# Starting the large SBUF tensors of an eight-core transformer block at multiples of 512 bytes

## The chip, the cores and the metric

One Trainium2 chip, all eight of its cores. Every core runs the same program on its own share of the tokens and there is no traffic between cores. The time is the device time in microseconds of the slowest core, as a median over executions. Each core has TensorE (PE; its loads of stationary operands are listed apart as PEld), VectorE (DVE), ScalarE (ACT), GpSimd (POOL) and SyncE (SP), and an on-chip memory, SBUF, of 128 partitions. A tensor of shape [128, a, b] takes one partition for each index of its first axis, and its a times b values lie in a row in that partition. The question of this document is at which byte of the partition such rows begin.

## What is computed

Half a feed-forward net, an attention and half a feed-forward net again, each behind a layer norm and each added to the residual:

```python
def _L0_attn_ref(x, Wq, bq, Wk, bk, Wv, bv, Wo, bo):
    q = jnp.einsum('bsd,ed->bse', x, Wq) + bq        # k and v likewise
    qk = jnp.einsum('bsd,btd->bst', q, k)
    theta = BASE_THETA + K_DOP * jax.nn.sigmoid(qk) + K_NOR * jnp.tanh(qk) + K_SERO * jax.nn.relu(qk)
    attn = jax.nn.softmax(theta, axis=-1)            # constants 0.5, 0.2, 0.15, 0.1
    out = jnp.einsum('bst,btd->bsd', attn, v)
    return jnp.einsum('bsd,ed->bse', out, Wo) + bo

def _L0_ffn_ref(x, k0, k1, k2, s0, s1, s2):          # kernels k are booleans, read as +1 and -1
    h = jnp.concatenate([x, -x], axis=-1)            # 128 -> 256
    h = jax.nn.relu(s0 * conn_dense(k0, h)) * 2      # -> 512
    h = jax.nn.relu(s1 * conn_dense(k1, h)) * 2      # -> 512
    return s2 * conn_dense(k2, h)                    # -> 128

x = x + 0.5 * ffn(layernorm(x))
x = x + attn(layernorm(x))
x = x + 0.5 * ffn(layernorm(x))
```

x is (4, 1024, 128) in float32. Core 2b + h has the 512 queries of half h of batch entry b; it runs the first net for all 1024 tokens of the entry, since the attention needs their keys and values, and the rest for its own 512.

## The kernel before

The program is written by hand, engine by engine, with a semaphore for each kind of step; the order of the steps on each engine stands in lists at the top of the file and in the bodies of the engine blocks. No scheduler and no pool moves anything. Every tensor in SBUF has a place of its own for the whole run, in the order in which the `sb(...)` calls stand, each at the next multiple of 32 bytes.

Tokens go through in units of 256 (`PAIR`): units 0 to 3 in the first net, units 4 and 5 in the second. `layer_0`, `layer_1` and `layer_2` are made of steps that `run_steps` issues (line 1017): one matmul takes a 128 by 128 block of weights `w0`, `w1` or `w2` as the stationary operand and 256 columns of `xn_t`, `h1` or `h2` as the moving one (the profile writes the moving operand first: `bank<-h,w`). These are float32r tensors, and each value is kept as a high and a low part, so that every product is made twice. `scores` (also line 1017) moves 512 columns of `key_t` past a block of `query_t`. `attend` (line 1083) multiplies the exponentials `p_t` with `value`, whose rows are 130 columns: 128 values and 2 columns of ones, which give the denominator. `p_t` and `value` are plain float32, and one such product shows up as two matmuls. Transposes (lines 985, 1053, 1058, 1078) move the identity `ident` past the tile that is to be turned. `centred_weights` (line 996) moves `k0_u8`, one byte for each value and four bytes from one value to the next, past `centre` in bfloat16. `keep_warm` (line 1089) multiplies zeros ahead of the first real work.

ACT writes the high parts from PSUM (line 411 for `h1` and `h2`), DVE the low parts (line 656), and DVE the terms of theta (lines 705, 710, 715) and the residuals (lines 667, 674). The input comes by DMA from the queues of SP and ACT, the output goes by two DMAs from `x_sb` at the end.

Where the tensors lie in the program before, as bytes from the start of a partition, with the remainder by 512:

```
x_sb      16512  128      w1     29408  224      xn_t   54944  160      terms   149216  224
k0_u8     20608  128      w2     37600  224      h1     63136  160      tanh_h  165600  224
w_raw     24192  128      ident  43296  288      h2     95904  160      tanh_f  181984  224
w0        27360  224      w_val  42784  288      key_t 128672  160      p_t     198368  224
centre    43808  288      xn     50848  160      value 140960  160      query_t 145120  224
```

The remainders by 64 are 0 for `x_sb`, `k0_u8` and `w_raw` and 32 for all the others in this list. A row of `value` is 520 bytes, so its eight rows begin at 0 and at 8 past a multiple of 16 by turns.

Of the kernel before, what the change touches and what calls it, by code (L numbers as in the profile page):

```python
# [7 lines left out]
F32 = mybir.dt.float32  # L8
F32R = mybir.dt.float32r
BF16 = mybir.dt.bfloat16  # L10
FP8 = mybir.dt.float8e4
U8 = mybir.dt.uint8

P = 128
EPS = 1e-5
K_SIGMOID, K_TANH, K_RELU = 0.2, 0.15, 0.1
HI, LO = 0, 1
START, DONE = 1, 2
# [75 lines left out]
def macaron_kernel(nc, x, w, b, bo, k0, k1, k2, s, out):  # L94
    CHUNKS, CH, D = x.shape
    F1, F2 = k0.shape[1], k1.shape[1]
    assert CHUNKS == 2 and D == P and tuple(k0.shape) == (2 * D, F1) and tuple(k2.shape) == (F2, D)
    NJ = CH // P
    T1, T2 = F1 // P, F2 // P
    assert NJ == 4 and T1 == 4 and T2 == 4  # L100
    VW = D + 2
    PAIR = 2 * P


# [7 lines left out]
    TILES = [range(2 * u, 2 * u + 2) for u in (0, 1, 2, 3, 0, 1)]  # L112

    with ExitStack() as ctx:
        def sb(name, shape, dt=F32):
            return ctx.enter_context(nc.sbuf_tensor(name, shape, dt))

        def sem(name):
            return ctx.enter_context(nc.semaphore(name))

        x_sb = sb("x_sb", [P, 2 * NJ, D])
        k0_u8 = sb("k0_u8", [P, 2, F1], U8)
        k1_u8 = sb("k1_u8", [P, T1, F2], U8)
        k2_u8 = sb("k2_u8", [P, T2, D], U8)
        w_raw = sb("w_raw", [P, 4, D])
        b_col = sb("b_col", [P, 3, 1])
        s_row = sb("s_row", [1, 3])
        ones_row = sb("ones_row", [1, P])
        s_col = sb("s_col", [P, 3])
        bo_wide = sb("bo_wide", [P, D])  # L130

        w0 = sb("w0", [P, T1, P], F32R)
        w1 = sb("w1", [P, T1, T2, P], F32R)
        w2 = sb("w2", [P, T2, D], F32R)
        w_sum = sb("w_sum", [P, 3, 1])
        w_shift = sb("w_shift", [P, 3, 1])
        w_bias = sb("w_bias", [P, 3, D])
        wo_t = sb("wo_t", [P, D])
        w_query = sb("w_query", [P, 2, D], F32R)
        w_val = sb("w_val", [P, D])  # L140
        ident = sb("ident", [P, P])
        centre = sb("centre", [P, 2, P], BF16)
        zeros = sb("zeros", [P, P], BF16)
        eps_mhalf = sb("eps_mhalf", [P, 2, NJ])
        half_sign = sb("half_sign", [P, 2])
        mag = sb("mag", [P, 3])
        ffn_scale = sb("ffn_scale", [P, 1])
        ffn_t = sb("ffn_t", [P, 5, PAIR])

        stats = sb("stats", [P, 3, 2 * NJ, 6])  # L150
        mean_var = sb("mean_var", [P, 3, 2 * NJ, 2])
        rstd = sb("rstd", [P, 2, 2 * NJ])
        token_scale = sb("token_scale", [P, 3, 2, 2 * NJ])
        xn = sb("xn", [P, 2 * NJ, D])

        xn_t = sb("xn_t", [P, 4, 2, PAIR], F32R)
        h1 = sb("h1", [P, 4, 2, T1, PAIR], F32R)
        h2 = sb("h2", [P, 4, 2, T2, PAIR], F32R)

        key_t = sb("key_t", [P, 2, 2, CH], F32R)  # L160
        key_f = sb("key_f", [P, 4, PAIR])
        value = sb("value", [P, 2 * NJ, VW])
        query_t = sb("query_t", [P, 2, CH], F32R)
        terms = sb("terms", [P, 2, NJ, CH])
        tanh_h = sb("tanh_h", [P, 2, NJ, CH])
        tanh_f = sb("tanh_f", [P, 2, NJ, CH])
        p_t = sb("p_t", [P, 2, NJ, CH])
        row_max = sb("row_max", [P, 2, NJ])
        max_step = sb("max_step", [P, NJ])
        half_0_scale = sb("half_0_scale", [P, NJ])  # L170
        half_0_out = sb("half_0_out", [P, NJ, VW])
        both_out = sb("both_out", [P, NJ, D])
        den = sb("den", [P, NJ])
        rden = sb("rden", [P, NJ])

# [90 lines left out]
        def key_cols(g):  # L266
            return slice(g % 2 * PAIR, (g % 2 + 1) * PAIR)

# [21 lines left out]
        def att_ps(h, j):  # L290
            return bank[ATT_BANK[h][j]][:, 0:VW]

# [18 lines left out]
        def _(pool):  # L311
            def constants():
# [7 lines left out]
                                        channel_multiplier=1).then_inc(centre_done, 1)  # L320
                nc.gpsimd.memset(eps_mhalf[:, 0, :], EPS).then_inc(const_step, 1)
                nc.gpsimd.memset(eps_mhalf[:, 1, :], -0.5).then_inc(const_step, 1)
                nc.gpsimd.memset(value[:, :, D:VW], 1.0).then_inc(ones_done, 1)
                pool.wait_ge(const_step, 4)
# [654 lines left out]
        def _(pe):  # L979
# [101 lines left out]
            def attend(h, j):  # L1081
                for t in range(NJ):
                    last = nc.tensor.matmul(att_ps(h, j), p_t[:, h, j, t * P:(t + 1) * P],  # L1083
                                            value[:, h * NJ + t, :], start=(t == 0), stop=(t == NJ - 1))
                last.then_inc(attends_ps, 1)

            def keep_warm(n, b_):
# [185 lines left out]
            scores(1, 2, [(1, 0, 0)])  # L1273
            pe.wait_ge(tanh_full_done, nth(TANH_FULL, 0, 2))
            attend(0, 1)
            scores(1, 3, [(0, 1, 0), (1, 0, DONE)])
            scores(1, 2, [(0, 1, DONE)])
            pe.wait_ge(exps_done, nth(EXPS, 0, 0))
            pe.wait_ge(theta_done, nth(THETA, 0, 2))
            transpose_theta(0, 2)  # L1280
            pe.wait_ge(half_0_saved, nth(SAVES, 1))
            attend(0, 0)
            values(3, 1)
            pe.wait_ge(exps_done, nth(EXPS, 0, 2))
            attend(0, 2)
            pe.wait_ge(theta_done, nth(THETA, 1, 0))
            pe.wait_ge(value_done, nth(VALUE_OUT, 3))
# [112 lines left out]
```

## Time and profile before

| | |
|---|---|
| time, median of 2 executions | 73.31 us (73.08 and 73.53) |
| the profiled execution, its own time | 72.9 us |
| its span on the slowest core (core 7), first to last instruction | 70.6 us |
| spans of the eight cores | 69.0 to 70.6 us |
| PE busy on core 7 | 66.1 us, 94% of the span |
| DVE, ACT, POOL busy | 54.1, 37.6, 13.5 us |

The time is 2.3 us longer than the span: what lies ahead of the first and behind the last instruction. Matmuls overlap in the pipeline, so the mean duration of one (some 280 ns) says little; how fast PE goes is read from a row of matmuls in a run, by the time from the start of the first to the start of the last, divided by their number less one. The granted clock of PE stands as 1.0 on nearly all cores, 1.0 being 2.4 GHz.

### The profile page before, as it was taken

The page shows a single profiled execution, that of the slowest core. Times are in us where ns is not written, and L with a number is a line of the kernel's source. Part 1 is how long each engine was busy: PE and PEld are TensorE (multiplying, and loading weights), DVE is VectorE, ACT ScalarE, POOL GpSimd, SP SyncE. Part 2 cuts the span into 40 slices and gives each one's busy share as a digit, 9 for nine tenths or more (in the row PEclk, how much of TensorE's full clock was granted, in tenths as well). Part 3 has the DMA queues.
Part 4 walks back from the last instruction along what each step waited for, and adds up shares of the span by engine and source line. Part 5 has one row for each costly group of instructions (what it writes and reads, how often), then busy time and mean ns, then how long its engine had stood idle before and what let it go on. Part 6 is the DMA issues. An engine that isn't in the chain of part 4 may idle for free.

```text
span 70.6 us, 1375 instructions; the slowest of 8 cores (69.0 to 70.6 us)
## 1 busy us (share of the span) xinstructions
PE 66.1 (94%) x506; PEld 61.7 (87%) x506; DVE 54.1 (77%) x164; ACT 37.6 (53%) x85; POOL 13.5 (19%) x43
## 2 busy tenths in 40 slices
PE   4999999999999999999998899979999999999950
PEld 4968999999999999998885679967899999999940
DVE  1049759964767679999999999899999966591660
ACT  0722547433553560298378969977785803914400
POOL 5403000389800013540040000000000000282000
PEclk9999999999999999999999999999999999999999
DMA  0767700000000000000000000000000000000003
GB/s 0 232 97 212 194 8 0 9 0 0 0 0 0 0 5 9 0 0 0 0 5 0 0 0 0 0 0 9 0 0 0 0 0 0 0 9 0 0 15 134
DMA packets 2248, 1.66 MB, mean 23 GB/s; under 512 B 322, under 2 KB 2114, under 8 KB 2242
## 3 DMA queue, kind: packets, MB, share of 16 engines
q1 hardware_dynamic: 1826, 1.31, 7.1%
q10 hardware_dynamic: 416, 0.26, 1.2%
q8 instruction: 4, 0.07, 0.4%
q14 instruction: 2, 0.02, 0.1%
HBM read 1.31 MB, written 0.26 MB: 22 GB/s over the span
## 4 chain that ended last, share of the span: by engine, by line
PE 80%; DVE 12%; ACT 2%; issue 2%
PE bank L1017 56%; PE bank L1083 6%; PE bank L1078 4%; PE bank L1089 4%; PE bank L985 3%; DVE terms L705 3%; DVE terms L715 2%; PE bank L1058 2%; DVE x_sb L667 2%; PE bank L996 1%; PE bank L1053 1%; DVE terms L710 1%; DVE xn L690 1%; ACT p_t L447 1%; DVE x_sb L674 1%
## 5 line engine op out<-in xcount | busy, mean ns | idle before, releaser
L1017 PE MATMUL bank<-h,w 128*128 128x256 f32 x232 | 31.8, 285 | 0.0
L1017 PEld LDWEIGHTS bank<-h,w 128*128 128x128 f32 x232 | 28.9, 189 | 0.2
L656 DVE SCALAR_TENSOR_TENSOR h<-bank,h 128x512 fp32r<-128x512 f32 x24 | 15.9, 685 | 6.5 <-ACT h L411 6.5
L411 ACT ACTIVATE h<-bank 128x512 fp32r<-128x512 f32 x24 | 13.7, 598 | 9.3 <-PE bank L1017 8.5
L1017 PE MATMUL bank<-xn_t,w 128*128 128x256 f32 x48 | 9.4, 327 | 0.0
L1083 PE MATMUL bank<-value,p_t 128*128 128x130 f32 x64 | 8.6, 277 | 0.1
L1017 PE MATMUL bank<-key_t,query_t 128*128 128x512 f32 x24 | 8.3, 434 | 0.2 <-ACT key_t L424 0.2
L1083 PEld LDWEIGHTS bank<-value,p_t 128*128 128x128 f32 x64 | 7.9, 191 | 0.4 <-ACT p_t L447 0.3
L1017 PEld LDWEIGHTS bank<-xn_t,w 128*128 128x128 f32 x48 | 7.9, 226 | 0.1
L344 POOL TENSOR_TENSOR token_scale<-mean_var,eps_mhalf 128x2 f32<-128x2 f32 x6 | 1.2, 195 | 31.2 <-DVE mean_var L685 31.2
L680 DVE BATCH_NORM_STATS2 stats<-x_sb 128x6 f32<-128x128 f32 x20 | 4.8, 281 | 2.7 <-DMA x_sb<-x_dram 2.7
L406 ACT ACTIVATE xn_t<-bank 128x256 fp32r<-128x256 f32 x6 | 2.3, 384 | 7.9 <-PE bank L985 7.9
L710 DVE SCALAR_TENSOR_TENSOR terms<-terms,row_max,tanh_h 128x512 f32<-128x512 f32 x8 | 5.9, 746 | 0.0
L447 ACT ACTIVATE p_t<-bank 128x512 f32<-128x512 f32 x8 | 4.9, 609 | 1.6 <-PE bank L1078 1.6
L715 DVE SCALAR_TENSOR_TENSOR terms<-tanh_f,terms 128x512 f32<-128x512 f32 x8 | 5.4, 685 | 0.0
L1078 PE MATMUL bank<-ident,terms 128*128 128x128 f32 x32 | 4.9, 277 | 0.4 <-DVE terms L715 0.4
L443 ACT ACTIVATE tanh_f<-bank 128x512 f32<-128x512 f32 x8 | 4.7, 603 | 0.7 <-DVE terms L705 0.7
L1017 PEld LDWEIGHTS bank<-key_t,query_t 128*128 128x128 f32 x24 | 4.1, 189 | 1.1 <-ACT key_t L424 0.6
L1078 PEld LDWEIGHTS bank<-ident,terms 128*128 128x128 f32 x32 | 3.7, 140 | 1.4 <-DVE terms L715 1.0
L439 ACT ACTIVATE tanh_h<-bank 128x512 f32<-128x512 f32 x8 | 4.6, 618 | 0.1
L347 POOL TENSOR_TENSOR token_scale<-token_scale,eps_mhalf 128x2 f32<-128x2 f32 x6 | 4.2, 706 | 0.5
L1089 PE MATMUL bank<-zeros 128*128 128x128 bf16 x27 | 3.3, 313 | 1.0 <-DVE zeros L608 1.0
(81 smaller groups left out, 79.2 us busy)
## 6 DMA issues: line engine op xcount, KB each, us to landing
k_u<-k_dram ACTq DMA_DIRECT2D x2, 128.0 KB, 3.0
x_sb<-x_dram SPq DMA_DIRECT2D x2, 128.0 KB, 3.1
x_sb<-x_dram SPq DMA_DIRECT2D x1, 256.0 KB, 5.6
w_raw<-w_dram SPq DMA_DIRECT2D x1, 256.0 KB, 5.9
out_dram<-x_sb SPq DMA_DIRECT2D x2, 128.0 KB, 1.7
k_u<-k_dram SPq DMA_DIRECT2D x1, 128.0 KB, 5.2
k_u<-k_dram SPq DMA_DIRECT2D x1, 64.0 KB, 5.3
bo_wide<-bo_dram SPq DMA_DIRECT2D x1, 64.0 KB, 5.1
```

The costliest lines, as they stand in the source:

```text
L411: nc.scalar.activation(out_ap, z, ACT.Relu).then_inc(done, 1)
L439: nc.scalar.activation(tanh_h[:, h, j, :], score_ps(h, j), ACT.Tanh, scale=0.5).then_inc(tanh_half_done, 1)
L443: nc.scalar.activation(tanh_f[:, h, j, :], score_ps(h, j), ACT.Tanh).then_inc(tanh_full_done, 1)
L447: nc.scalar.activation(p_t[:, h, j, :], theta_ps(h, j), ACT.Exp, scale=K_RELU).then_inc(exps_done, 1)
L656: nc.vector.scalar_tensor_tensor(out_ap, z, 0.0, high.bitcast(F32), ALU.max, ALU.subtract).then_inc(done, 1)
L680: last = nc.vector.bn_stats(stats[:, ln, j, :], x_sb[:, j, :])
L710: nc.vector.scalar_tensor_tensor(terms[:, h, j, :], terms[:, h, j, :], row_max[:, h, j:j + 1], tanh_h[:, h, j, :], ALU.subtract, ALU.add). ...
L715: nc.vector.scalar_tensor_tensor(terms[:, h, j, :], tanh_f[:, h, j, :], K_TANH / (K_SIGMOID / 2), terms[:, h, j, :], ALU.mult, ALU.add).th ...
L1017: last = nc.tensor.matmul(out_ap, lhs, rhs, start=(n == 0 and bool(at & START)), stop=(n == len(made) - 1 and bool(at & DONE)), skip_group ...
L1078: last = nc.tensor.transpose(theta_ps(h, j)[:, cols], terms[:, h, j, cols], ident[:])
L1083: last = nc.tensor.matmul(att_ps(h, j), p_t[:, h, j, t * P:(t + 1) * P], value[:, h * NJ + t, :], start=(t == 0), stop=(t == NJ - 1))
L1089: nc.tensor.matmul(bank[b_][:, 0:P], zeros[:], zeros[:], start=True, stop=True)
```

## The change

Each large tensor is asked for at a multiple of 512 bytes; the small ones (biases, statistics, scales) and `bo_wide` stay at multiples of 32. The eight rows of `value` are allocated 160 columns wide (640 bytes) instead of 130, of which `attend` reads the first 130. The rows of `half_0_out` stay 130 wide. No step is added, taken away or moved: on every engine the same instructions stand in the same order with the same waits. In the built program every tensor of the list above then begins at remainder 0 by 512 (`x_sb` at 16896, `h1` at 64512, `value` at 142336, and so on).

```diff
+LINE = 512
...
     VW = D + 2
+    VS = D + 32
...
-        def sb(name, shape, dt=F32):
-            return ctx.enter_context(nc.sbuf_tensor(name, shape, dt))
+        def sb(name, shape, dt=F32, align=32):
+            return ctx.enter_context(nc.sbuf_tensor(name, shape, dt, align_bytes=align))
...
-        x_sb = sb("x_sb", [P, 2 * NJ, D])
-        k0_u8 = sb("k0_u8", [P, 2, F1], U8)
+        x_sb = sb("x_sb", [P, 2 * NJ, D], align=LINE)
+        k0_u8 = sb("k0_u8", [P, 2, F1], U8, align=LINE)
...
-        h1 = sb("h1", [P, 4, 2, T1, PAIR], F32R)
-        h2 = sb("h2", [P, 4, 2, T2, PAIR], F32R)
+        h1 = sb("h1", [P, 4, 2, T1, PAIR], F32R, align=LINE)
+        h2 = sb("h2", [P, 4, 2, T2, PAIR], F32R, align=LINE)
...
-        value = sb("value", [P, 2 * NJ, VW])
+        value = sb("value", [P, 2 * NJ, VS], align=LINE)
...
                     last = nc.tensor.matmul(att_ps(h, j), p_t[:, h, j, t * P:(t + 1) * P],
-                                            value[:, h * NJ + t, :], start=(t == 0), stop=(t == NJ - 1))
+                                            value[:, h * NJ + t, 0:VW], start=(t == 0), stop=(t == NJ - 1))
```

The lines left out give `align=LINE` in the same way to `k1_u8`, `k2_u8`, `w_raw`, `w0`, `w1`, `w2`, `w_bias`, `wo_t`, `w_query`, `w_val`, `ident`, `centre`, `zeros`, `ffn_t`, `xn`, `xn_t`, `key_t`, `key_f`, `query_t`, `terms`, `tanh_h`, `tanh_f`, `p_t`, `half_0_out` and `both_out`.

## Rows read from the trace of the kernel before

**Rows 1.** The cores: span and mean granted clock.

```profile
core 1: 69.0 us, clock 1.000
...
core 6: 69.3 us, clock 1.000
core 7: 70.6 us, clock 1.000
```

**Rows 2.** The page, core 7: busy time of each engine, and the chain's shares.

```profile
PE 66.1 (94%) x506; PEld 61.7 (87%) x506; DVE 54.1 (77%) x164; ACT 37.6 (53%) x85; POOL 13.5 (19%) x43
...
PE 80%; DVE 12%; ACT 2%; issue 2%
```

**Rows 3.** The chain of core 7 in order of time: start, length, what.

```profile
11.66 12.26 PE bank L1017 x104
...
40.66 1.43 PE bank L1017 x6
...
50.63 0.90 PE bank L1083 x8
51.53 0.44 PE bank L1078 x4
...
67.89 0.58 DVE x_sb L674 x2
```

**Rows 4.** Timeline of PE, core 7: start, us, what.

```profile
4.86 1.03 PE L996 MATMUL bank<-k_u,centre 128*128 128x256 fp8e4 x4
...
6.90 2.71 PE L1017 MATMUL bank<-xn_t,w 128*128 128x256 f32 x12
9.45 0.38 PE L985 MATMUL bank<-ident,x_sb 128*128 128x128 f32 x2
...
15.50 5.58 PE L1017 MATMUL bank<-h,w 128*128 128x256 f32 x46
```

**Rows 5.** Timeline of PE, core 1, its first 8 us.

```profile
4.47 0.63 PE L996 MATMUL bank<-k_u,centre 128*128 128x256 fp8e4 x4
...
5.91 2.04 PE L1017 MATMUL bank<-xn_t,w 128*128 128x256 f32 x12
7.79 0.38 PE L985 MATMUL bank<-ident,x_sb 128*128 128x128 f32 x2
```

**Rows 6.** Timeline of PE, core 6, the first net's second layer.

```profile
14.43 5.38 PE L1017 MATMUL bank<-h,w 128*128 128x256 f32 x46
```

**Rows 7.** Groups by line, core 7, PE: count, busy us, mean ns.

```profile
L1017 PE MATMUL bank<-h,w 128*128 128x256 f32 x232 | 31.8, 285 | 0.0
L1017 PE MATMUL bank<-xn_t,w 128*128 128x256 f32 x48 | 9.4, 327 | 0.0
L1083 PE MATMUL bank<-value,p_t 128*128 128x130 f32 x64 | 8.6, 277 | 0.1
...
L1017 PE MATMUL bank<-key_t,w_query 128*128 128x256 f32 x6 | 1.5, 282 | 0.0
```

**Rows 8.** Groups by line, core 7, loads of the stationary operand in transposes.

```profile
L1058 PEld LDWEIGHTS bank<-ident,xn 128*128 128x128 f32 x8 | 0.9, 141 | 0.7 <-DVE xn L690 0.6
...
L1003 PEld LDWEIGHTS bank<-ident,w_raw 128*128 128x128 f32 x1 | 0.1, 141 | 0.0
```

**Rows 9.** Groups by line, core 7, DVE and ACT.

```profile
L656 DVE SCALAR_TENSOR_TENSOR h<-bank,h 128x512 fp32r<-128x512 f32 x24 | 15.9, 685 | 6.5 <-ACT h L411 6.5
...
L715 DVE SCALAR_TENSOR_TENSOR terms<-tanh_f,terms 128x512 f32<-128x512 f32 x8 | 5.4, 685 | 0.0
...
L428 ACT ACTIVATE key_f<-bank 128x256 f32<-128x256 f32 x4 | 1.5, 380 | 0.1
L435 ACT ACTIVATE value<-bank 128x256 f32<-128x256 f32 x4 | 1.4, 410 | 0.0
```

**Rows 10.** The DMA view, core 7: queue, packets, MB, share; issues, us to landing.

```profile
q1 hardware_dynamic: 1826, 1.31, 7.1%
...
out_dram<-x_sb SPq DMA_DIRECT2D x2, 128.0 KB, 1.7
```

More of the change, by code:

```diff
@@ L114, in macaron_kernel @@
     with ExitStack() as ctx:
-        def sb(name, shape, dt=F32):
-            return ctx.enter_context(nc.sbuf_tensor(name, shape, dt))
+        def sb(name, shape, dt=F32, align=32):
+            return ctx.enter_context(nc.sbuf_tensor(name, shape, dt, align_bytes=align))
         def sem(name):
             return ctx.enter_context(nc.semaphore(name))
-        x_sb = sb("x_sb", [P, 2 * NJ, D])
-        k0_u8 = sb("k0_u8", [P, 2, F1], U8)
-        k1_u8 = sb("k1_u8", [P, T1, F2], U8)
-        k2_u8 = sb("k2_u8", [P, T2, D], U8)
-        w_raw = sb("w_raw", [P, 4, D])
+        x_sb = sb("x_sb", [P, 2 * NJ, D], align=LINE)
+        k0_u8 = sb("k0_u8", [P, 2, F1], U8, align=LINE)
+        k1_u8 = sb("k1_u8", [P, T1, F2], U8, align=LINE)
+        k2_u8 = sb("k2_u8", [P, T2, D], U8, align=LINE)
+        w_raw = sb("w_raw", [P, 4, D], align=LINE)
         b_col = sb("b_col", [P, 3, 1])
@@ L130, in macaron_kernel @@
         bo_wide = sb("bo_wide", [P, D])
-        w0 = sb("w0", [P, T1, P], F32R)
-        w1 = sb("w1", [P, T1, T2, P], F32R)
-        w2 = sb("w2", [P, T2, D], F32R)
+        w0 = sb("w0", [P, T1, P], F32R, align=LINE)
+        w1 = sb("w1", [P, T1, T2, P], F32R, align=LINE)
+        w2 = sb("w2", [P, T2, D], F32R, align=LINE)
         w_sum = sb("w_sum", [P, 3, 1])
         w_shift = sb("w_shift", [P, 3, 1])
[L137 to L143, printed above, removed]
+        w_bias = sb("w_bias", [P, 3, D], align=LINE)
+        wo_t = sb("wo_t", [P, D], align=LINE)
+        w_query = sb("w_query", [P, 2, D], F32R, align=LINE)
+        w_val = sb("w_val", [P, D], align=LINE)
+        ident = sb("ident", [P, P], align=LINE)
+        centre = sb("centre", [P, 2, P], BF16, align=LINE)
+        zeros = sb("zeros", [P, P], BF16, align=LINE)
         eps_mhalf = sb("eps_mhalf", [P, 2, NJ])
@@ L147, in macaron_kernel @@
         ffn_scale = sb("ffn_scale", [P, 1])
-        ffn_t = sb("ffn_t", [P, 5, PAIR])
+        ffn_t = sb("ffn_t", [P, 5, PAIR], align=LINE)
         stats = sb("stats", [P, 3, 2 * NJ, 6])
@@ L153, in macaron_kernel @@
         token_scale = sb("token_scale", [P, 3, 2, 2 * NJ])
-        xn = sb("xn", [P, 2 * NJ, D])
-        xn_t = sb("xn_t", [P, 4, 2, PAIR], F32R)
-        h1 = sb("h1", [P, 4, 2, T1, PAIR], F32R)
-        h2 = sb("h2", [P, 4, 2, T2, PAIR], F32R)
-        key_t = sb("key_t", [P, 2, 2, CH], F32R)
-        key_f = sb("key_f", [P, 4, PAIR])
-        value = sb("value", [P, 2 * NJ, VW])
[L163 to L167, printed above, removed]
+        xn = sb("xn", [P, 2 * NJ, D], align=LINE)
+        xn_t = sb("xn_t", [P, 4, 2, PAIR], F32R, align=LINE)
+        h1 = sb("h1", [P, 4, 2, T1, PAIR], F32R, align=LINE)
+        h2 = sb("h2", [P, 4, 2, T2, PAIR], F32R, align=LINE)
+        key_t = sb("key_t", [P, 2, 2, CH], F32R, align=LINE)
+        key_f = sb("key_f", [P, 4, PAIR], align=LINE)
+        value = sb("value", [P, 2 * NJ, VS], align=LINE)
+        query_t = sb("query_t", [P, 2, CH], F32R, align=LINE)
+        terms = sb("terms", [P, 2, NJ, CH], align=LINE)
+        tanh_h = sb("tanh_h", [P, 2, NJ, CH], align=LINE)
+        tanh_f = sb("tanh_f", [P, 2, NJ, CH], align=LINE)
+        p_t = sb("p_t", [P, 2, NJ, CH], align=LINE)
         row_max = sb("row_max", [P, 2, NJ])
@@ L170, in macaron_kernel @@
         half_0_scale = sb("half_0_scale", [P, NJ])
-        half_0_out = sb("half_0_out", [P, NJ, VW])
-        both_out = sb("both_out", [P, NJ, D])
+        half_0_out = sb("half_0_out", [P, NJ, VW], align=LINE)
+        both_out = sb("both_out", [P, NJ, D], align=LINE)
         den = sb("den", [P, NJ])
```

## The prediction

> **What bounds the kernel now.** I read the chain of work that ended last first, then the timeline of PE, then the groups by line. PE is busy for 66.1 of 70.6 us, and 80% of the chain is PE, 12% DVE and 2% ACT [rows 2]. So an edit that moves no instruction can gain or lose in three ways only: each matmul starts sooner or later behind the one before it, the steps of DVE and ACT on the chain take more or less, or a transfer lands at another time.
>
> How fast PE goes must come from runs of like matmuls. On core 7 the chain has 104 of 256 columns in 12.26 us, that is 118 ns each [rows 3]; the longest run of one form, 46 in 5.58 us, gives (5.58 - 0.28) / 45 = 118 ns, 0.28 us being one matmul's own length [rows 4]. At 2.4 GHz, one column a cycle, 256 columns would take 107 ns. The same 46 matmuls on core 6 take 5.38 us, 113 ns each [rows 6]. Program, addresses and granted clock are the same on both cores [rows 1]; only the moment at which the run begins differs. So there are two paces, 113 and 118 ns, and both lie above the 107 ns of the columns. That gap is all that a better place in memory could earn on PE.
>
> **The change part by part.** The instruction lists of all five engines are the same before and after, so no DMA is moved past another and no wait is new. What is left is four sorts of access.
>
> *Matmuls with 256 and 512 columns.* 232 + 48 + 6 = 286 matmuls have 256 columns [rows 7]; some 12 of them, on core 7, ran at half pace (6.90 to 9.45 us, 0.21 us each [rows 4]), which leaves 274. If the new starts took away the whole gap: 274 x (118 - 107) = 3.0 us; from the faster pace it would be 274 x (113 - 107) = 1.6 us. The 512-column ones run at 1.43 / 6 = 0.238 us [rows 3] against 0.213 us for their columns, so 24 x 0.025 = 0.6 us more, but they lie among waits for DVE and ACT, and I count half. So the gain is between 0 and 3.3 us. Which end? Three rows speak for 0. First, the excess goes with the number of columns: 11 ns at 256, 25 ns at 512. A run that begins in the wrong place would pay once, at its start. Secondly, the k0 matmuls move 256 columns whose elements lie four bytes apart, as float32 ones do, from an address that is already a multiple of 128; core 1 ran four of them between 4.47 and 4.94 us, their own tail overlapping the next row: (0.63 - 0.28) / 3 = 117 ns [rows 5]. That is the pace of the layers, whose tensors start at 32 past a multiple of 64. A start at a multiple of 128 did not buy 107 ns. Thirdly, core 6 changes its pace without any change of address. What speaks for a gain is that no tensor before starts at a multiple of 256, so that this step is not in the trace. I take 0.
>
> The Trainium skill (SBUF — State Buffer, Specifications) puts the line of SBUF at 16 bytes and asks for two hits on each line. By that rule rows of float32 that start at a multiple of 32 have nothing to gain from 512; the two layer paces and the k0 rows agree with it.
>
> *The rows of `value`.* Every other row begins 8 bytes past a multiple of 16. One run of 8 attends takes 0.90 us, 112.5 ns each, for 130 columns; 4 transposes with 128 columns take 0.44 us, 110 ns each [rows 3]. So the odd start costs at most 2.5 ns, and two of 130 columns more would by themselves ask for 1.7 ns. Over the 64 matmuls [rows 7] the gain lies between 0 and 0.16 us; I take 0.05 us, which is the 0.8 ns that the columns leave. ACT writes these rows in 410 ns where it writes contiguous ones in 380 ns [rows 9]: at most 4 x 0.03 = 0.12 us, on an engine with 2% of the chain, so 0.
>
> *Stationary operands, DVE and ACT.* Loads for transposes take 141 ns from `w_raw`, at remainder 0 by 64, and 141 ns from `xn`, at remainder 32 [rows 8]. DVE's step on two SBUF tensors with the same remainder by 512 (224) takes 685 ns, the same as the step on PSUM and one SBUF tensor at 160 [rows 9]. So neither the source nor an equal remainder shows in DVE's time, and these parts are 0, within some 5 ns in 685. For the 12% of the chain that are DVE that is 0.06 us either way.
>
> *The transfers.* On the chain of core 7 no DMA stands ahead of the output: the next step after the last DVE step (67.89 us) is the second output transfer, 1.7 us to landing [rows 3, 10]. Input packets take 7.1% x 16 x 70.6 us / 1826 = 44 ns each [rows 10]. `x_sb` moves from 128 to 0 past a multiple of 256. If that spared a tenth of the time of the packets, the output would land some 0.05 to 0.1 us sooner, and the inputs some 0.1 to 0.5 us on a core that waits for them. Core 7 did not lose its first 9 us to DMA: its 12 matmuls from 6.90 us took until 9.45, core 1's took from 5.91 to 7.79 us [rows 4, 5]. I take 0.05 us.
>
> The Trainium skill (DMA: Bandwidth & Descriptors, How a descriptor splits into AXI transactions) says that a descriptor which doesn't start at a multiple of 256 bytes fetches from the boundary below. By it each kilobyte of `x_sb` would now take 32 beats of 32 bytes and not 36, an estimate of a ninth less for the output. No row here shows it.
>
> **The sum.** 72.9 - 0.05 - 0.05 = 72.8 us against the profiled execution. The median of the shown executions is 73.31 us, 0.4 above it, so I forecast 73.2 us, no change that can be told. For this kernel, about 2% (1.5 us) is what a measurement can tell from no change. The slowest core is slowest because of its first 9 us, and the cores differ by 1.6 us there (spans 69.0 to 70.6 [rows 1]), so the time of one kernel can wander by half a microsecond for reasons that the change doesn't touch.
>
> **The rivals.** *The gap closes.* If a start at a multiple of 256 or 512 lets PE take one column a cycle, the matmuls earn 3.0 to 3.3 us and the time is 73.3 - 3.1 = 70.2 us. For it: 80% of the chain is PE, and the gap is real and on nearly every matmul. Against it: the three rows above. I give it 0.14. If only the slower pace went and all matmuls ran at 113 ns, that would be 274 x 4.6 ns = 1.3 us, hence 72.0 us, still within 2%; it is part of the forecast's lower end.
>
> *PE's two streams collide.* Before, the moving tensor (`h1` at 160) and the stationary one (`w1` at 224) stand 64 bytes apart by 512, and so do `xn_t` and `w0`, `key_t` and `query_t`. Afterwards both stand at 0. Something in time, not in address, already makes 5 ns between 113 and 118 ns; if it is the two reads meeting in one place of the memory, an equal remainder could make them meet always. At 118 ns for all it costs nothing on core 7, which is there already. It turns the sign once it adds more than 1.5 us / 274 = 5.5 ns a matmul, a third pace as far above 118 as 118 is above 113. With 10 ns, 274 x 10 = 2.7 us, so 76.0 us. For it: the two paces are unexplained. Against it: theta's tensors share a remainder and DVE shows nothing, and the two paces come and go at a fixed distance of 64 bytes, so the distance alone doesn't choose between them. I give it 0.09.
>
> *The change doesn't reach the chip.* The starts are those of the built program, so that one is out but for a few per cent, and its time would be the forecast's.
>
> **How the numbers follow.** Forecast 0.77, closing gap 0.14, collision 0.09. The forecast's own bounds are 73.2 with 1.3 us down (the slower pace gone), 0.3 more down for transfers and `value`, and 0.9 us up for one core's bad start and a small collision: 71.6 to 74.1 us. This leaves out both rivals, 0.23, less the part of the closing gap that is only half a gain; I call that 0.2 and keep these ends. Faster by over 2% is below 71.8 us: 0.14 and a little of the forecast's lower end, 0.15. Slower by over 2% is above 74.8 us: 0.09. Within 2%: 0.76.
>
> **What would show it.** In the profile of the changed kernel runs of matmuls with 256 columns should still be found at 113 and 118 ns, and in no stretch at 107; runs of 8 attends should take 0.89 us, DVE's 512-column steps 685 ns, ACT's write of `value` 380 to 410 ns; and the time from 9.3 us to the last matmul should be as long as before on most cores. I am wrong if a run of layer matmuls stands at 107 ns, or at over 120 ns, or if the first 9 us of all cores get shorter together.

## The result and the profile after

The changed kernel is slower: 73.55 us as a median of 11 executions (72.65 to 74.2), against 73.10 us of 10 of the kernel before (71.96 to 73.76). The ratio is 1.0146, with a 95% interval from 1.0086 to 1.0206. It compares only the executions counted as fast, within 1.5% of their kernel's fastest: 4 of the 10 before (median 72.41 us) and 9 of the 11 after (73.47 us). The forecast was 73.2 us and no change that can be told. The time lies within its range, but the ratio's interval lies wholly above 1.

The page and the cores of the changed kernel, to be read beside [rows 1, 2]:

```profile
PE 66.9 (94%) x506; PEld 62.9 (88%) x506; DVE 54.1 (76%) x164; ACT 37.6 (53%) x85; POOL 13.5 (19%) x43
...
PE 80%; DVE 12%; ACT 2%; issue 2%
```

```profile
core 1: 70.0 us, clock 1.000
...
core 6: 69.7 us, clock 1.000
core 7: 71.5 us, clock 1.000
```

The span of core 7 grew from 70.6 to 71.5 us. DVE, ACT and POOL are busy for as long as before to a tenth of a microsecond; PE is busy 0.8 us longer. So it is PE, and the run of 46 second-layer matmuls says how. It stands in the timeline of PE (start, length, what), here of core 6 and of core 7 after:

```profile
14.25 5.68 PE L1019 MATMUL bank<-h,w 128*128 128x256 f32 x46
```

```profile
15.97 5.68 PE L1019 MATMUL bank<-h,w 128*128 128x256 f32 x46
```

Before, core 6 took 5.38 us and core 7 5.58 us [rows 4, 6]. Now both take 5.68 us, and so do the other six: (5.68 - 0.28) / 45 = 120.0 ns a matmul. The two paces of 113 and 118 ns have given way to a single third one, slower than both, the same on all eight cores.

The chain of core 7 in order of time (start, length, what) shows where this adds up, first three rows of before that did not stand above, then the rows after:

```profile
33.18 0.33 PE bank L1058 x2
...
53.98 1.00 PE bank L1017 x8
...
67.00 0.26 PE bank L1053 x2
```

```profile
12.06 12.49 PE bank L1019 x104
...
33.90 0.33 PE bank L1060 x2
...
41.38 1.42 PE bank L1019 x6
...
51.33 0.90 PE bank L1085 x8
52.23 0.44 PE bank L1080 x4
...
54.67 1.02 PE bank L1019 x8
...
67.87 0.25 PE bank L1055 x2
...
68.76 0.59 DVE x_sb L676 x2
```

The last step of DVE starts 0.87 us later than before (68.76 against 67.89 us [rows 3]). By stages: up to the run of 104 matmuls 0.40 us (12.06 against 11.66); from there to the last transposes of keys in the first net 0.32 us (21.84 against 21.52); the attention between them -0.03 us (20.77 against 20.80); the second net 0.18 us (13.20 against 13.02). The 0.50 us of the two nets are the pace. The 0.40 us at the beginning are more time at half pace on this core, as its timeline of PE has it:

```profile
6.70 2.91 PE L1019 MATMUL bank<-xn_t,w 128*128 128x256 f32 x12
9.41 0.63 PE L987 MATMUL bank<-ident,x_sb 128*128 128x128 f32 x2
```

The two transposes from 9.41 us still take 0.63 us, where the same two took 0.38 us before [rows 4]. The typical core doesn't have this: the median over all cores of all executions went from 69.5 us (11 executions of the kernel before, shown with the experiments) to 70.0 us (12 executions). The nets and the typical core thus agree on half a microsecond, 0.7%.

The medians of all executions differ by 0.45 us, which is the same half microsecond. The ratio's middle, 1.46% or 1.1 us, asks for twice that; its lower end, 0.86% or 0.6 us, is nearly what the pace explains, and no row accounts for the rest.

The rest after, groups by line and DMA, beside [rows 9, 10]:

```profile
L658 DVE SCALAR_TENSOR_TENSOR h<-bank,h 128x512 fp32r<-128x512 f32 x24 | 15.9, 686 | 7.0 <-ACT h L413 7.0
...
L717 DVE SCALAR_TENSOR_TENSOR terms<-tanh_f,terms 128x512 f32<-128x512 f32 x8 | 5.4, 686 | 0.0
...
L430 ACT ACTIVATE key_f<-bank 128x256 f32<-128x256 f32 x4 | 1.5, 381 | 0.1
L437 ACT ACTIVATE value<-bank 128x256 f32<-128x256 f32 x4 | 1.4, 413 | 0.0
```

```profile
q1 hardware_dynamic: 1826, 1.31, 7.1%
...
out_dram<-x_sb SPq DMA_DIRECT2D x2, 128.0 KB, 1.7
```

DVE's steps, ACT's writes and the transfers didn't change: 686 ns for 685, 413 for 410, 1.7 us for 1.7.

### The profile page after: what moved, and what is told of

Read it like the earlier page. It is cut to its first block, busy times and chain, and to the rows that moved or that the text cites. A ratio compares the mean times of both kernels' runs of the same rounds, so it can differ in the third digit from the quotient of the medians.

```text
span 71.5 us, 1375 instructions; the slowest of 8 cores (69.5 to 71.5 us)
## 1 busy us (share of the span) xinstructions
PE 66.9 (94%) x506; PEld 62.9 (88%) x506; DVE 54.1 (76%) x164; ACT 37.6 (53%) x85; POOL 13.5 (19%) x43
## 4 chain that ended last, share of the span: by engine, by line
PE 80%; DVE 12%; ACT 2%; issue 2%
PE bank L1019 56%; PE bank L1085 6%; PE bank L1080 4%; PE bank L1091 4%; PE bank L987 3%; DVE terms L707 3%; DVE terms L717 2%; PE bank L1060 2%; DVE x_sb L669 2%; PE bank L998 1%; DVE terms L712 1%; PE bank L1055 1%; DVE xn L692 1%; ACT p_t L449 1%; DVE x_sb L676 1%
## 5 line engine op out<-in xcount | busy, mean ns | idle before, releaser
L1019 PE MATMUL bank<-h,w 128*128 128x256 f32 x232 | 32.4, 288 | 0.0
L1019 PEld LDWEIGHTS bank<-h,w 128*128 128x128 f32 x232 | 29.5, 192 | 0.2
L1019 PE MATMUL bank<-xn_t,w 128*128 128x256 f32 x48 | 9.9, 338 | 0.0
```

The costliest lines, as they stand in the source:

```text
L1019: last = nc.tensor.matmul(out_ap, lhs, rhs, start=(n == 0 and bool(at & START)), stop=(n == len(made) - 1 and bool(at & DONE)), skip_group ...
```

## The experiments

The theory after the result (D): the pace of a run of layer matmuls is set by the distance, by 512 bytes, between the start of the stationary operand (`w0`, `w1`, `w2`) and that of the moving one (`xn_t`, `h1`, `h2`). It was 64 and became 0. The rivals: where the moving operand itself starts (S), where the weights themselves start (W), and that the loss is elsewhere (N). All kernels but one leave the computation as it is; they put unused bytes ahead of one group of tensors, and where needed behind it, so that all later tensors keep their remainders. Since single executions of one kernel differ by a microsecond and more, for instance by how long a core stays at half pace, the test is the run of 46 matmuls, and the times stand beside it. Medians and core spans take in all executions of a kernel.

**The changed kernel with the weights 64 bytes on (e1).**

```diff
+        sb("pad_w_ahead", [P, 64], U8, align=LINE)
-        w0 = sb("w0", [P, T1, P], F32R, align=LINE)       # w1 and w2 likewise
+        w0 = sb("w0", [P, T1, P], F32R)
```

> The changed kernel with w0, w1 and w2 alone moved 64 bytes on (remainder 64 by 512; all other large tensors stay at 0). Theory D (the distance between the stationary and the moving operand by 512 sets the pace): the distance of before is back, so runs of layer matmuls stand at 113 and 118 ns on different cores, and the time is within 0.5% of before. Theory S (the start of the moving operand at a multiple of 512 sets it): h1 and xn_t still begin at 0, so every core stays at 120.0 ns, and the time is 1 to 1.5% above before. Theory N (the change's loss lies in the first 9 us or in the transfers, and the paces are beside the point): the time stays 1 to 1.5% above before at either pace.

The run on core 6 and on core 7 (timeline of PE):

```profile
14.09 5.38 PE L1020 MATMUL bank<-h,w 128*128 128x256 f32 x46
```

```profile
14.34 5.58 PE L1020 MATMUL bank<-h,w 128*128 128x256 f32 x46
```

Three cores took 5.38 us and five 5.58 us: 113 and 118 ns are back. The median is 73.09 us (6 executions) against 73.15 us of the kernel before (11, the same for e1 to e4), the median core span 69.3 against 69.5 us. Every large tensor still starts at a multiple of 64, and all but the weights at multiples of 512. S and N fall.

**The kernel before with the weights where the moving operand starts (e2).**

```diff
+        sb("pad_w_ahead", [P, 448], U8)
         w0 = sb("w0", [P, T1, P], F32R)
...
+        sb("pad_w_behind", [P, 64], U8)
         w_sum = sb("w_sum", [P, 3, 1])
```

> The kernel before with w0, w1 and w2 alone moved so that they begin at remainder 160 by 512, where h1, h2 and xn_t begin (distance 0 in place of 64); every other tensor keeps its remainder. Theory D: 120.0 ns a matmul in all long runs on all cores, as in the changed kernel, and a time 0.7 to 1.5% above before. Theory S: no tensor begins at a multiple of 64 that did not before, so 113 and 118 ns and the time of before. Theory N: the time of before.

The run on core 6, the timeline of PE:

```profile
14.44 5.68 PE L1019 MATMUL bank<-h,w 128*128 128x256 f32 x46
```

5.68 us on all eight cores, 120.0 ns, with no other tensor's remainder changed: the pace of the changed kernel, from the distance alone. The median is 73.78 us (6 executions) against 73.15, the median core span 70.0 against 69.5 us.

**The moving operand moved onto the weights (e9).**

```diff
+        sb("pad_moving_ahead", [P, 64], U8)
         xn_t = sb("xn_t", [P, 4, 2, PAIR], F32R)
...
+        sb("pad_moving_behind", [P, 448], U8)
         key_t = sb("key_t", [P, 2, 2, CH], F32R)
```

> The moving tensors xn_t, h1 and h2 moved by 64 to remainder 224, where w0, w1 and w2 stand before and here (distance 0); all others keep their remainders. All kernels so far moved the weights. Theory D (the distance): 120.0 ns on all cores, as with the weights moved onto the moving tensors. Rival theory W (where the weights themselves begin sets the pace): the weights are where they were, so 113 and 118 ns.

The run on core 6:

```profile
14.25 5.68 PE L1019 MATMUL bank<-h,w 128*128 128x256 f32 x46
```

120.0 ns on all eight cores. The weights stood where they had given 113 and 118 ns. W falls as well. One execution took 74.04 us, one of the kernel before on that chip 72.69.

One more rival needs no run of its own: that the loads of the weights meet not the moving columns but the accesses of ACT and DVE to `h1` and `h2`, which have the moving operand's remainder. ACT and DVE work beside this run by turns. In the changed kernel on core 6 every step from one start to the next is 120 ns, with ACT alone, DVE alone or both at work beside it; before, on the same core, every step is 113 or 114 ns in all three cases. So it is not they.

**Other distances (e3 to e8, e10, e11).** The edit is that of e2 with other sizes of the first pad, and the rest of 512 behind: 64 for a distance of 128, 192 for 256, 480 for 32, 32 for 96, 128 for 192, 160 for 224, 496 for 48 and 16 for 80 (the last two with starts at multiples of 16). For instance e3:

```diff
+        sb("pad_w_ahead", [P, 64], U8)
...
+        sb("pad_w_behind", [P, 448], U8)
```

> The kernel before with w0, w1 and w2 alone moved to remainder 288, a distance of 128 from the moving operand in place of 64; the rest keeps its remainders. Theory D says that the pace depends on the distance but not on which side: a lock at one pace between 107 and 120 ns, the same on all cores, or the two paces of before; the time goes with it by 0.25 us for each ns. Theory S and theory N: 113 and 118 ns, time of before.

> The kernel before with w0, w1 and w2 alone moved to remainder 416, a distance of 256, as far as two starts can be apart by 512. Theory D, if the two reads meet less the farther apart they are: 113 ns or less on all cores and 0.5 to 1.5% faster than before. Theory D without that order: any one pace between 107 and 120 ns. Theory S and theory N: 113 and 118 ns, time of before.

> Weights at a distance of 32 from the moving operand by 512 (remainder 192), rest as before. The distances so far gave 120.0 ns at 0 and at 256, 118.7 ns at 128, and 113 or 118 ns at 64. Theory D with a period of 256 and the two reads meeting less the farther they are apart: between the paces of 0 and 64, so 116 to 120 ns, or two paces. Rival theory P (each distance has a pace of its own that says nothing of its neighbours): anything from 107 to 120 ns.

> Weights at a distance of 96 (remainder 256), rest as before. Theory D with nearness: between the paces of 64 and 128, two paces of 113 and 118 ns or one of about 118 ns. Theory P: anything; 113 ns on all cores would be the place to look for a faster kernel, by some 0.3 us.

> Weights at a distance of 192 (remainder 352), that is 64 the other way round if the period is 256. If the sign of the distance doesn't matter: 113 and 118 ns as at 64. If it does (the load of the next block starts after the moving operand's own read and meets it in one order only): one pace of 118 to 120 ns, or a lower one.

> Weights at a distance of 224 (remainder 384), 32 the other way round by 256. If the sign doesn't matter: the pace of the kernel with distance 32. If it does: another pace. No theory here gives 107 ns, since the excess stayed at 6 ns or more at every distance so far.

> Weights at a distance of 48 (remainder 208, a multiple of 16 alone), rest as before. Theory D with nearness: between the 118.4 ns of distance 32 and the 113 and 118 ns of 64. Theory P: anything; one pace of 113 ns on all cores would be a place for a kernel 0.3 us faster than before.

> Weights at a distance of 80 (remainder 240), rest as before. Theory D with nearness: between 113 and 118 ns (64) and 117.3 to 118.7 ns (96). Theory P: anything, as for 48.

The run in the timeline of PE, in the order of these expectations: distance 128, 256, 32, 96 (cores 1 and 0), 192 (cores 2 and 1), 224, 48 (core 2), 80; the others are of core 6.

```profile
14.28 5.62 PE L1019 MATMUL bank<-h,w 128*128 128x256 f32 x46
```

```profile
14.41 5.68 PE L1019 MATMUL bank<-h,w 128*128 128x256 f32 x46
```

```profile
13.99 5.61 PE L1019 MATMUL bank<-h,w 128*128 128x256 f32 x46
```

```profile
14.00 5.56 PE L1019 MATMUL bank<-h,w 128*128 128x256 f32 x46
```

```profile
14.61 5.62 PE L1019 MATMUL bank<-h,w 128*128 128x256 f32 x46
```

```profile
14.17 5.38 PE L1019 MATMUL bank<-h,w 128*128 128x256 f32 x46
```

```profile
14.05 5.58 PE L1019 MATMUL bank<-h,w 128*128 128x256 f32 x46
```

```profile
14.56 5.53 PE L1019 MATMUL bank<-h,w 128*128 128x256 f32 x46
```

```profile
14.61 5.58 PE L1019 MATMUL bank<-h,w 128*128 128x256 f32 x46
```

```profile
14.38 5.62 PE L1019 MATMUL bank<-h,w 128*128 128x256 f32 x46
```

Less 0.28 us and divided by 45, with the number of cores:

| distance by 512 | pace of the run, ns | time, us (kernel before on that chip) |
|---|---|---|
| 0 (after, e2, e9) | 120.0 on all | after 73.55 (73.10); e2 73.78 (73.15); e9 74.04 (72.69), one execution |
| 32 (e5) | 118.2 to 118.4 on all | 72.61 (73.33), one execution |
| 48 (e10) | 117.8 on all | 73.77 (72.69), one |
| 64 (before, e1, e12 below) | 113.3 on 1 core and 117.8 on 7 before; on 3 and 5 in e1; on 4 and 4 in e12 | e1 73.09 (73.15) |
| 80 (e11) | 118.7 to 118.9 on all | 72.64 (72.69), one |
| 96 (e6) | 117.3 on 4, 118.7 on 4 | 73.55 (73.33), one |
| 128 (e3) | 118.7 on all | 73.51 (73.15) |
| 192 (e7) | 113.3 on 4, 117.8 on 4 | 72.58 (73.33), one |
| 224 (e8) | 116.7 on all | 73.24 (73.33), one |
| 256 (e4) | 120.0 on all | 73.80 (73.15) |

(The row of before in the table is that of its one profile.) The distances of 0 and 256 give the same pace, and 64 and 192 the same two. At 0 every step is 120 ns; at 128 the steps go round between 115 and 122 ns, so that 118.7 is a mean. Where there were several executions, the time goes with the pace: a median 0.6 us above before at 120.0 ns (e2, e4), 0.4 above at 118.7, none at 113 and 118. The single executions scatter by more than that and say nothing on the time. That the pace improves steadily with the distance doesn't hold: 80 is slower than 64, and 32 and 224, equally far from 0 by 256, differ by 1.7 ns. The expectation that 256 would be the best place was wrong altogether: it is the worst, with 0. No distance holds all cores at 113 ns, and none gives less.

**What the last 6 ns are (e12).** 40 matmuls are added at the end of PE's program, whose product nobody reads.

```diff
+            for _ in range(40):
+                nc.tensor.matmul(bank[2][:, 0:PAIR], zeros[:], centre[:].rearrange("p a n -> p (a n)"),
+                                 start=True, stop=True)
```

> The kernel before with 40 matmuls added at the end of PE's program: 256 columns of bfloat16 (centre) past a block of bfloat16 zeros, into a bank that nobody reads any more. It asks what the 6 ns are by which even the better pace (113 ns) lies above the 107 ns of 256 columns. Theory B (they go with the operands' four bytes a column): 107 to 109 ns for these two-byte columns. Theory L (each load of a stationary block costs a fixed time that the moving columns can't hide): 113 ns or more here too, since every one of these matmuls has its load.

The run on core 7, timeline of PE:

```profile
67.42 4.54 PE L1360 MATMUL bank<-centre,zeros 128*128 128x256 bf16 x40
```

(4.54 - 0.28) / 39 = 109 ns for the same 256 columns with two bytes each, and a load with every matmul. So a load by itself does not hold 256 columns to 113 ns; the excess goes with the four-byte operands (theory B), though this run changes both operands at once and doesn't say which of them counts. `zeros` begins 512 bytes behind `centre`, so the distance here is 0, at which the layers go at 120.0 ns: the loss is not one of every pair with equal remainders. The kernel with this stretch took 74.54 us, the added work included.

## Why the prediction was wrong

*The step that failed* is "Matmuls with 256 and 512 columns ... I take 0", with its bounds of 0 to 3.3 us of gain. It weighed the new place of each tensor by itself and asked only what a better start could earn. The runs show that the start of a tensor by itself does nothing here (e1: all at multiples of 64 or 512, 113 and 118 ns) and that the distance between two of them does (e2, e9: 120.0 ns). The term should have had a loss as its other end: measured it is 0.32 + 0.18 = 0.50 us on core 7, and 0.5 us in the median core span. By the prediction's own signs runs should still have stood at 113 and 118 ns; none did.

*One of the three rows for 0 was misread.* The 117 ns of the k0 matmuls [rows 5] are a mean with a longer first step in it: they start at 4.472, 4.598, 4.711 and 4.824 us, so their own step is 113 ns. A start at a multiple of 128 still didn't buy 107 ns. But these matmuls say nothing of the layers: in the changed kernel, where `k0_u8` and `centre` both stand at 0, core 0 steps through them at 113 and 114 ns, as core 1 did before.

*The rival "PE's two streams collide"* named what happened: equal remainders, and a third pace above 118 ns, the same on every core. Its price was wrong. It was costed from 5.5 ns a matmul upward, as what would turn the sign by 2%, and given 0.09. The third pace came at 2 ns above the slower and 7 ns above the faster of the old ones. In time that is 0.5 us, which the forecast's range held as "a small collision", and it counted as no change. That 73.55 us lies so near the forecast is luck: the term was wrong, and the collision happened to cost little. The reason against it, that the two paces come and go at a fixed distance, was true and proved nothing: at 64 bytes the pace is open, at 0 it is not.

*What held.* "The gap closes" was rightly refused: no start and no distance brought a run of float32r matmuls under 113 ns. DVE at 685 ns [rows 9] came out at 686, the second output transfer at 1.7 us both times [rows 10], and 8 attends at 0.90 us [rows 3] at 0.90. The 512-column `scores`, whose distance changed too (64 to 0), took 1.42 us for 6 where they took 1.43 [rows 3]: no loss is seen in them.

The term for the rows of `value` came as well. Read from the starts of single matmuls, one step in four between attends took 115 ns on core 7 before and 111 or 112 ns after; the mean step of the eight cores, longer first steps left out, went from between 112.5 and 112.9 ns to between 111.7 and 112.1 ns. That is 0.7 ns where 0.8 was forecast, 0.045 us over 64 matmuls. The change also brought `p_t` and `value` to the same remainder, so no run says that the odd start alone was the cause; it does say that equal remainders did not slow these matmuls.

*What did not come.* The 0.05 us for the output are not seen; the row of 1.7 us is no finer than a tenth. ACT's write of `value` stayed at 413 ns, so the 30 ns over a contiguous write do not come from rows that begin 8 bytes past a multiple of 16.

That the pace depends on the distance is shown. That the load of the next stationary block and the reading of the moving columns meet in the same part of the memory, and wait for one another there, is the reading that fits, but no row here shows the meeting itself. The Trainium skill (SBUF — State Buffer, Who interferes with whom) gives PE two independent read ports, one for the moving operand and one for the loads, and says that it never waits on anyone. These runs don't agree that the two streams leave each other alone, since the pace went from 113 and 118 to 120 ns with nothing but where the two operands lie, and the measurement decides. Where one would wait for the other is not shown. From the 16-byte line of SBUF in the Trainium skill (SBUF — State Buffer, Specifications) the prediction took that the layers gain nothing from 512; that held, and it had no bearing on the loss.

What stays open: why a distance of 64 or 192 admits two paces and what chooses between them, the order of the paces over the distances, which operand's four bytes make the last 6 ns, and the part of the ratio beyond 0.6 us.

## What to carry to other kernels

Where float32r matmuls of 256 columns follow each other with a load each, look at the start of the stationary and of the moving tensor together: an equal remainder by 256 bytes cost 0.5 us of 70 here, and aligning everything to a round number is what brought it about. Leave 64 bytes between them: 64 and 192 were the only distances at which some cores went at 113 ns. Read the pace from a long run on every core, since the trace gives it to a few tenths of a nanosecond while the times scatter by a microsecond. The attends, the 512-column `scores` and the bfloat16 matmuls here did not show the loss at equal remainders. When a change touches the place of two things, bound the pair and not each by itself, and bound it on both sides.

## What the runs showed of the hardware that was not expected

PE has stable paces: the same 46 matmuls take 5.38 or 5.58 us on different cores of one execution at the same addresses and a granted clock of 1.0, and a core keeps its pace through that run. It does not keep it through the program: core 6 of the kernel before, which took 5.38 us for the 46, went at (0.87 - 0.28) / 5 = 118 ns in one stretch of the second net and at (3.45 - 0.28) / 28 = 113 ns in another:

```profile
54.28 0.87 PE L1017 MATMUL bank<-h,w 128*128 128x256 f32 x6
```

```profile
60.77 3.45 PE L1017 MATMUL bank<-h,w 128*128 128x256 f32 x29
```

With operands at equal remainders all eight cores take 5.68 us. At a distance of 256, as far apart as two starts can be by 512, the pace is again exactly that of 0.
